# Turning x into the query layout, and splitting the first query weights, inside the cross K/V projection

## What was changed

The K/V stage is unrolled and gets eight PSUM banks. A group is now ordered V, V, then the eight K in a row, then the other six V. In groups 0 to 2, `lnT` (the normalised tile of x turned and split into its halves, 12 of 16 tiles) and the next group's context tiles stand between those V. The context halves lie in the last 512 columns of the buffers that hold the turned x. The statistics of x (`rstd`) are finished at the start. In group 3 the four chunks of the first query weights are loaded and split. The load order at the start is context tile 0, four weight chunks, context tiles 1 to 3, then the rest; ten chunks are split before the first V, the others between K steps. The last stores are waited for in the cross-attention, by the queue that reads them back. The prologue there makes four query products, each followed by one of the last four tiles of x.

```diff
-        ps = [ctx.enter_context(nc.psum_tensor(f"psK{n}", [P, 512], F32)) for n in range(4)]
+        ps = [ctx.enter_context(nc.psum_tensor(f"psK{n}", [P, 512], F32)) for n in range(8)]
...
-        steps = [("v", 0, 0), ("k", 0, 0), ("k", 1, 0), ("rope", 0, 0)]
-        for n in range(2, 8):
-            steps += [("k", n, 0), ("rope", n - 1, 0), ("v", n - 1, 0)]
-        steps += [("rope", 7, 0), ("v", 7, 0)]
-        steps += [("ct", t, 1) for t in range(4)]
...
+        def group(i):
+            out = [("v", i, 0), ("v", i, 1)]
+            for n in range(8):
+                out.append(("k", i, n))
+                if n:
+                    out.append(("rope", i, n - 1))
+            out += [("lnT", i, 0)] if i < 3 else []
+            for t in range(1, 4):
+                if i < 3:
+                    out.append(("ct", i + 1, t - 1))
+                out.append(("v", i, 2 * t))
+                if t == 1:
+                    out.append(("rope", i, 7))
+                if i < 3:
+                    out.append(("lnT", i, t))
+                out.append(("v", i, 2 * t + 1))
+                if i == 3:
+                    out.append(("wq", i, t - 1))
+            if i < 3:
+                out.append(("ct", i + 1, 3))
+            else:
+                out.append(("wq", i, 3))
+            return out
+
+        steps = [("ct", 0, t) for t in range(4)]
+        steps[1:1] = [("rstd", 0, 0)]
+        for i in range(GROUPS):
+            steps += group(i)
+        banked = [x for x in steps if x[0] in ("ct", "k", "v", "lnT")]
...
-        chunk_order = [("v", 2 * k) for k in range(KT)] + [("k", g) for g in range(3)]
-        chunk_order += [("v", 2 * k + 1) for k in range(KT)] + [("k", g) for g in range(3, G)]
+        chunk_order = [("v", 2 * k) for k in range(KT)] + [("v", 2 * k + 1) for k in range(KT)] + [("k", g) for g in range(G)]
...
+        BEFORE = {("v", 0, 0): range(0, 10)}
+        BEFORE.update({("k", 0, n): range(10 + n, 11 + n) for n in range(6)})
...
+            load_ctx(0, 0)
+            for c in range(4):
+                load_w(c)
+            for t in range(1, 4):
+                load_ctx(0, t)
+            for c in range(4, NCH):
+                load_w(c)
...
-            for r in range(2):
-                sp.wait_ge(s_ko[r].sem, s_ko[r].at(GROUPS, -1))
-                sp.wait_ge(s_vo[r].sem, s_vo[r].at(GROUPS, -1))
...
         # ScalarE
+                for c in BEFORE.get((kind, i, n), ()):
                     act.wait_ge(w_in[c % RING].sem, w_in[c % RING].at(0, c // RING))
-                    nc.scalar.activation(hi, st(c), ACT.Copy).then_inc(w_hi.sem, 1)
+                    nc.scalar.activation(chunks[c][2], st(c), ACT.Copy).then_inc(w_hi.sem, 1)
...
-                    act.wait_ge(s_vp.sem, s_vp.at(i, -1))
+                    if i > 0:
+                        done, event = (s_kp, 7) if n == 0 else (s_vp, 2 * n + 1)
+                        act.wait_ge(done.sem, done.at(i - 1, event))
...
+                if kind == "lnT":
+                    act.wait_ge(s_xp.sem, s_xp.at(i, n))
+                    nc.scalar.activation(tile_of(xt_h, (4 * i + n) * P), bank(kind, i, n)[:, :].rearrange("p (k t) -> p k t", k=KT),
+                                         ACT.Copy).then_inc(s_xh.sem, 1)
...
+                if kind == "wq":
+                    act.wait_ge(q_in[n].sem, q_in[n].at(0, 0))
+                    act.wait_ge(s_kp.sem, s_kp.at(3, 7))
+                    nc.scalar.activation(w1_h[:, n * 512:(n + 1) * 512], wq_st[:, n * 512:(n + 1) * 512], ACT.Copy).then_inc(q_hi.sem, 1)
...
         # VectorE
+                if kind == "lnT":
+                    v.wait_ge(s_xh.sem, s_xh.at(i, n))
+                    c = (4 * i + n) * P
+                    nc.vector.tensor_tensor(tile_of(xt_l, c), bank(kind, i, n)[:, :].rearrange("p (k t) -> p k t", k=KT),
+                                            tile_of(xt_h, c).bitcast(F32), ALU.subtract).then_inc(s_xl.sem, 1)
+                    if n < 2:
+                        ln(i, n + 2)
...
+                    if n in (5, 6) and i < 3:
+                        ln(i, n - 5)
...
+                if kind == "wq":
+                    v.wait_ge(q_hi.sem, q_hi.at(0, n))
+                    nc.vector.tensor_tensor(w1_l[:, n * 512:(n + 1) * 512], wq_st[:, n * 512:(n + 1) * 512],
+                                            w1_h[:, n * 512:(n + 1) * 512].bitcast(F32), ALU.subtract)
...
         # cross_attention, all engines
-            for kind, n in tiles_through(0, 4) + [("w", c) for c in range(RING)] + [("ready", 4)]:
-                prologue(kind, n)
             for h in range(HPG):
-
-                tiles = tiles_through(4 + 3 * h, 7 + 3 * h)
-                for at_, (kind, n) in enumerate(tiles):
-                    if at_ == (0 if eng is nc.tensor else 6):
-                        step(-1, "q", GROUPS, h, True)
+                step(-1, "q", GROUPS, h, True)
+                if h:
+                    step(-1, "rope", GROUPS, h - 1, True)
+                for kind, n in tiles_through(12 + h, 13 + h):
                     prologue(kind, n)
-                step(-1, "rope", GROUPS, h, True)
+            step(-1, "rope", GROUPS, HPG - 1, True)
             prologue("ready", TILES)
...
-            for c in range(RING):
-                load_w1(0, c)
+            for r in range(2):
+                sp.wait_ge(m["k_stored"][r].sem, m["k_stored"][r].at(GROUPS, -1))
+                sp.wait_ge(m["v_stored"][r].sem, m["v_stored"][r].at(GROUPS, -1))
             load_kv(0, 0)
```

More of the change, by code:

```diff
@@ L315, in build @@
         self_attention(nc, at, io, locals())
+        xtx_h, xtx_l = at("xtx_h", XT, [KT * T], F32R), at("xtx_l", XT + 32, [KT * T], F32R)
+        wq_h, wq_l = at("wq_h", WR, [KT * 512], F32R), at("wq_l", WR + 8, [KT * 512], F32R)
+        stage_x = at("stage_x", F0, [4 * 512], F32)
+        k_stored, v_stored = ([Signal(nc, outer, f"{n}_stored{r}", 4, 16) for r in range(2)] for n in "kv")
         cross_keys_values(nc, at, io, locals())
@@ L752, in cross_keys_values @@
     WR, XT, ER, F0 = m["WR"], m["XT"], m["ER"], m["F0"]
-    cosx, sinx, ident, kscr, vscr = m["cosx"], m["sinx"], m["ident"], m["kscr"], m["vscr"]
+    cosx, sinx, ident, kscr, vscr, xr, mv, rstd = (m[n] for n in ("cosx", "sinx", "ident", "kscr", "vscr", "xr", "mv", "rstd"))
+    s_ko, s_vo = m["k_stored"], m["v_stored"]
     wk_h = at("wkx_h", WR, [G * KT * P], F32R)
@@ L766, in cross_keys_values, with ctx_cols, tile_of @@
     vs = at("v_out", F0 + 28, [2 * 512], F32)
+    xn = at("xn_k", F0 + 32, [2 * D], F32)
+    def ctx_cols(t, k, first, n):
+        c = k * T + 3 * GT + first
+        return t[:, c:c + n]
+    def tile_of(t, first):
+        return t[:, :].rearrange("p (k t) -> p k t", k=KT)[:, :, first:first + P]
     with ExitStack() as ctx:
-        ps = [ctx.enter_context(nc.psum_tensor(f"psK{n}", [P, 512], F32)) for n in range(4)]
+        ps = [ctx.enter_context(nc.psum_tensor(f"psK{n}", [P, 512], F32)) for n in range(8)]
         def sig(name, per, step=1):
-            return Signal(nc, ctx, name, per, step, base=1)
+            return Signal(nc, ctx, name, per, step)
         w_in = [sig(f"k_w_in{r}", 0, 16) for r in range(RING)]
         w_hi, w_lo = sig("k_w_hi", 0), sig("k_w_lo", 0)
+        q_in = [sig(f"k_wq_in{r}", 0, 16) for r in range(KT)]
+        q_hi = sig("k_wq_hi", 0)
         c_in = [sig(f"ctx_in{t}", 1, 16) for t in range(4)]
@@ L778, in cross_keys_values @@
         s_rh, s_rl = sig("k_hi", 8), sig("k_lo", 8)
-        s_ko = [sig(f"k_stored{r}", 4, 16) for r in range(2)]
         s_vp, s_v = sig("v_psum", 8), sig("v_sbuf", 8)
-        s_vo = [sig(f"v_stored{r}", 4, 16) for r in range(2)]
+        s_xn, s_xp, s_xh, s_xl = sig("k_xn", 4), sig("k_xnT_psum", 4), sig("k_xT_hi", 4), sig("k_xT_lo", 4)
         norm = Rstd(nc, ctx, m, "k_ln")
         block = ctx.enter_context(nc.Block())
-        steps = [("v", 0, 0), ("k", 0, 0), ("k", 1, 0), ("rope", 0, 0)]
@@ new lines, in cross_keys_values, with bank, freed @@
+        steps = [("ct", 0, t) for t in range(4)]
[3 more added lines that the diff above has]
+        banked = [x for x in steps if x[0] in ("ct", "k", "v", "lnT")]
+        def bank(*use):
+            return ps[banked.index(use) % 8]
+        def freed(*use):
+            n = banked.index(use) - 8
+            if n < 0:
+                return None
+            kind, i, e = banked[n]
+            return {"ct": s_cl, "k": s_t1, "v": s_v, "lnT": s_xl}[kind], i, e
@@ L821, in cross_keys_values @@
                 chunks.append((src, 1, wv_h[:, cols], wv_l[:, cols]))
+        NCH = len(chunks)
         st = lambda c: stage[:, (c % RING) * 512:(c % RING + 1) * 512]
+        BEFORE = {("v", 0, 0): range(0, 10)}
+        BEFORE.update({("k", 0, n): range(10 + n, 11 + n) for n in range(6)})
         @block.sync
@@ L827, in _, with load_ctx @@
                 sp.sem_clear(signal.sem)
[L828 to L835, removed]
```

(159 more changed lines are left out.)

41 lines of the change are left out of this document (22 added, 19 removed).

## What the kernel has to compute

```python
x = x + _L0_attn_ref(_layernorm(x), ...)
x = x + _L0_xattn_ref(_layernorm(x), ctx_4096, ctx_4096, pos, mask, Wq, Wk, Wv, Wo)
x = x + _L0_ffn_ref(_layernorm(x), ...)

def _L0_xattn_ref(query, key, value, position_ids, src_mask, Wq, Wk, Wv, Wo):
    H, KVH, D = 32, 8, 128
    q = (query @ Wq).reshape(nb, q_len, H, D).transpose(0, 2, 1, 3)
    k = (key @ Wk).reshape(nb, q_len, KVH, D).transpose(0, 2, 1, 3)
    v = (value @ Wv).reshape(nb, q_len, KVH, D).transpose(0, 2, 1, 3)
    q = q * cos + _rotate_half(q) * sin
    k = k * cos + _rotate_half(k) * sin
    ...  # scores, mask, softmax, attn @ v
    return x @ Wo
```

## Where the time went without the edit

| | |
|---|---|
| time, median of 3 | 2191.48 us (2189.67 to 2194.64) |
| the profiled execution | 2195.95 us, span 2194.2 us |
| granted TensorE clock, mean | 0.922 |
| TensorE, VectorE, ScalarE, GpSimd busy | 85%, 71%, 46%, 32% |
| K/V stage, first to last instruction on TensorE | 549.1 to about 754.6 us |
| first transpose of x for the queries | 761.8 us |

### Profiler output for the unedited kernel

The page is one execution under the profiler, slowest core; times in us unless marked ns, Lnnn a source line. Parts: engine busy times, 40 slices in busy tenths (PEclk is TensorE's granted clock), DMA queues, the critical chain, the costliest instruction groups (busy, mean ns, idle before and its releaser), DMA issues. The chain is left out here.

```text
span 2194.2 us, 34736 instructions
## 1 busy us (share of the span) xinstructions
PE 1860.2 (85%) x12064; PEld 1443.2 (66%) x12064; DVE 1554.7 (71%) x2450; ACT 1016.5 (46%) x1805; POOL 694.4 (32%) x628
## 2 busy tenths in 40 slices
PE   3767676776899879999999999999999868999998
PEld 2555565655777657777777777677776645777776
DVE  6697888885544467777777777777778757676665
ACT  2555464643544343444444444434344245555554
POOL 0544343431111112222322222322222234444443
PEclk8878687876899879999999999999999989999999
DMA  6000000000532310111101110201010043000000
GB/s 195 1 2 1 2 1 2 1 1 7 167 105 105 106 44 25 39 38 38 38 29 38 38 38 14 62 10 53 24 38 20 1 153 117 20 1 20 1 19 20
DMA packets 76469, 89.71 MB, mean 41 GB/s; under 512 B 9936, under 2 KB 47952, under 8 KB 76240
## 3 DMA queue, kind: packets, MB, share of 16 engines
q1 hardware_dynamic: 71376, 86.85, 12.3%
q10 hardware_dynamic: 4992, 1.49, 0.3%
HBM read 67.34 MB, written 20.97 MB: 40 GB/s over the span
## 5 line engine op out<-in xcount | busy, mean ns | idle before, releaser
L1337 POOL TENSOR_TENSOR swx<-swx,sinx 128x512 f32<-128x512 f32 x128 | 170.9, 1335 | 361.5 <-ACT swx L1293 361.5
L1644 POOL TENSOR_TENSOR acc_f<-acc_f 128x512 f32<-128x512 f32 x112 | 177.5, 1585 | 227.0 <-DVE acc_f L1653 227.0
L105 PE MATMUL psX<-wo_h,ot_h 128*128 128x512 f32 x512 | 209.0, 408 | 37.7 <-DVE x_res L1413 37.7
L1653 DVE SCALAR_TENSOR_TENSOR acc_f<-psF,gu_s,acc_f 128x512 f32<-128x512 f32 x224 | 166.4, 747 | 97.9 <-ACT acc_f L1598 86.9
L105 PE MATMUL psX<-xtx_h,wq_h 128*128 128x512 f32 x512 | 215.1, 420 | 3.9 <-issue 3.9
L107 PE MATMUL psX<-xtx_h,wq_l 128*128 128x512 f32 x512 | 202.4, 395 | 0.0
L106 PE MATMUL psX<-xtx_l,wq_h 128*128 128x512 f32 x512 | 201.6, 394 | 0.0
L107 PE MATMUL psX<-wo_h,ot_l 128*128 128x512 f32 x512 | 199.9, 391 | 0.0
L106 PE MATMUL psX<-wo_l,ot_h 128*128 128x512 f32 x512 | 199.7, 390 | 0.0
L1301 ACT ACTIVATE q_h<-t1x 128x512 f16<-128x512 f32 x128 | 80.8, 631 | 238.4 <-DVE t1x L1369 238.4
L1346 POOL TENSOR_TENSOR pr_x<-pr_x,mx_x 128x512 f32<-128x512 f32 x64 | 66.7, 1043 | 356.7 <-DVE mx_x L1388 356.7
(11 more groups left out here) (199 smaller groups left out, 5270.9 us busy)
## 6 DMA issues: line engine op xcount, KB each, us to landing
v_scratch<-v_out SPq DMA_DIRECT2D x32, 256.0 KB, 2.2
k_scratch<-k_out SPq DMA_DIRECT2D x32, 256.0 KB, 2.4
stage_x<-in_wq SPq DMA_DIRECT2D x32, 256.0 KB, 2.8
k_x<-k_scratch SPq DMA_DIRECT2D x32, 256.0 KB, 3.4
v_x<-v_scratch SPq DMA_DIRECT2D x32, 256.0 KB, 3.5
stage_x<-in_wo SPq DMA_DIRECT2D x32, 256.0 KB, 3.1
x_res<-in_x SPq DMA_DIRECT2D x4, 1024.0 KB, 14.0
ctx_in<-in_ctx SPq DMA_DIRECT2D x16, 256.0 KB, 4.0
```

Source lines behind the costliest of these rows:

```text
L105: nc.tensor.matmul(out, wh, xh, start=first, stop=False)
L1337: nc.gpsimd.tensor_tensor(sw[:, o:o + GT], sw[:, o:o + GT], sinx[:, c:c + GT], ALU.mult).then_inc(s_t2.sem, 1)
L1644: nc.gpsimd.tensor_tensor(a, a, b, ALU.add).then_inc(s_sum.sem, 1)
L1653: nc.vector.scalar_tensor_tensor(half, bank(kind, n, k)[:, :], scale(n % R, side, k), half, ALU.mult, ALU.add).then_inc(s_d.sem, 1)
```

## A guess before measuring

TensorE was taken to set the pace, waiting at its gaps for the ACT-DVE chain. The terms 8 + 2.6 - 1.5 - 2.7 = +6 us gave 2197 us, range 2182 to 2207.

## On the chip

New time over old: 1.0054, so slower.

The changed kernel takes 2202.32 us (median of 5, 2200.72 to 2206.74) against 2191.48 us before: ratio 1.0054, 95% interval 1.0039 to 1.0069, so slower by 8.5 to 15.1 us. Where it grows is read from milestones, counted from the end of self-attention (the last statistics of x on VectorE, 543.73 us before and 541.95 us after, on an unchanged part of the program). "First product" is the first V, "to queries" the gap from the last V to the first TensorE instruction of the next stage, "prologue" from there to the first scores read by VectorE. Every row is rounded by itself.

A forecast was written before the change was run, and what follows sets the result against it.

The forecast's parts named there:

- The boundary between two groups of context rows goes: K/V stage: every group boundary idles TensorE 2.5 us at clock 0.91; removing it saves about 4.5 us in each of three groups.
- Eight K in a row: Groups 1 and 2: each K takes 3.9 us against 2.65 of TensorE, which waits; a group takes about 51 us, +1.3 twice.
- The other way, 2182 us: K/V stage and queries: add takes 0.7 instead of 1.38 us, gaps vanish, queries at full clock; chance of faster 0.24.
- Start and group 0, +8 us: K/V stage start: late context tiles delay the first product by 3 us, split weights make K 4.5 us each; together +8.
- The last group and the way to the queries, -1.5 us: Last group: V evictions end about 7 us behind TensorE; queries start 51 us after its beginning against 52.3 before: -1.5.
- The prologue, -2.7 us: Cross-attention start: four heads, each 2.7 to 5.3 us of product plus about 6 us of chain, then scores' 2.5: -2.7.

## Looking back

### Why the prediction was right, by two mis-sized steps that happened to cancel

The main cause first: the change moves twelve tiles of x and the splits of the first query weights out of the prologue of the cross-attention, but the prologue (from its first TensorE instruction to the first scores read) does not become shorter, 46.3 us against 45.2. In its new order VectorE normalises the next tile only behind the cosine term of the query product and the rope of the head before. In the prologue TensorE waits 18.0 us for four normalised tiles where it had waited 9.6 us for sixteen, and its clock falls: 0.65 granted on average against 0.73. With only that order changed, so that the tile is normalised before the product is evicted, the prologue took 27.3 us and the kernel 0.9953 of the time before. The moved work meanwhile costs its price in the K/V stage: with the order of the K/V stage alone changed and the tiles left where they were, the kernel took 0.9979 of the time before, and its last V ended 12.2 us earlier than in the changed kernel.

The prediction said 2197 us, slower by 5.5, as the likeliest case, with 2207 us as the upper bound; the kernel took 2202.3, slower by 10.8. So the direction and the range held, and the size was half of the measured one. Its steps:

- **The boundary between two groups of context rows goes, about 4.5 us in each of three groups.** Right, and a little less: with the order alone a group took 45.5 us against 49.6, so 4.1 us, and TensorE was busy 20.00 us of each 20 at full clock. A product of twelve matmuls took 2.72 us there, not the 2.65 of the prediction, which left too much of the group to the boundary.
- **Eight K in a row run at 3.9 us each behind TensorE, which waits 2.2 us for the first normalised tile and 1 us for the third, with a clock dip.** Right in mechanism and close in size: the chain runs at 3.8 us; TensorE waited 1.9 us for the first tile of both groups, and 0.3 and 0.2 us for the second and third of group 1 alone; the clock dipped in group 2 alone (0.91 over 20 us). The groups took 50.4 and 51.0 us for a forecast of 51, so +2.3 us for +2.6. What made it a loss is the tile of x in the group and not the row of K, which costs TensorE nothing when no tile waits behind it. Normalising the first two tiles of a group three K earlier did not help: the wait moved to the third tile, 2.9 us, and the kernel took 2203.15 us.
- **The other way, 2182 us, if the add is not held up by GpSimd and takes 0.7 us.** It did not occur: in the row of K the add took 1.28 us beside GpSimd's multiply for the next K, and 0.68 us where GpSimd had already finished. What a faster add would have given was not tried.
- **Start and group 0, +8 us.** Mis-sized: +4.6 us. The first product came 1.6 us later and not 3, since the last context tile was turned 12.0 us after the end of self-attention instead of 10.4. In group 0 TensorE waited 4.0 us for the K weights that are split between evictions, and a K took 4.3 us where it did, for a forecast of 4.5.
- **The last group and the way to the queries, -1.5 us.** Right: -1.7 us (its own terms, 51 against 52.3, give -1.3). V evictions wait for their two store buffers, the last one ends at 761.56 us, 3.2 us behind TensorE, and the last query weights are split behind it, until 763.4 us. So the query product starts 6.9 us after the last V although the stores are no longer waited for at that place; before it was 7.2.
- **The prologue, -2.7 us.** Mis-sized, and with the wrong sign: +1.1 us. The prediction had the right mechanism, a serial chain of about 6 us for each head, but took a mean between full and half clock for the products, 4 us each. They took 4.6, 5.5, 5.0 and 4.7 us, 19.8 in all for a forecast of 16, where the second and third took 3.0 us at full clock once the tile was normalised first. With TensorE kept busy by matmuls that nobody reads, and nothing else changed, the prologue fell from 46.3 to 38.2 us.

Those two errors, 3.4 us too much at the start and 3.8 too little in the prologue, cancel, and that is luck, as nothing ties the one to the other. So the +6.3 us that the traces show up to the first scores read meet the forecast's +6 by accident, and the timed +10.8 us lie inside the range with 5 us to spare.

The Trainium skill, "TensorE: Matmul & The Clock Gate", section "HAM oscillation — how this bites in real kernels", describes a loop in which the waits between bursts of matmuls throttle the clock again, so that every burst starts slow. The trace agrees: in the prologue, behind waits of 6.9, 2.9, 5.0 and 5.0 us, products took 4.6, 5.5, 5.0 and 4.7 us, against 3.0 at full clock. "SBUF — State Buffer", section "Who interferes with whom" in the Trainium skill, says that a VectorE instruction with two SBUF inputs contends with a GpSimd instruction that reads SBUF. The trace agrees: an add whose own operands had been complete since 626.88 us began at 629.95 us, GpSimd ended its multiply for the next K at 630.69 and the add ended at 631.23 us, 0.54 us later and 1.28 us after its start, where 0.68 us are enough beside an idle GpSimd.

What stays open: the medians differ by 10.8 us (interval 8.5 to 15.1), the traces by 6.3 us up to the first scores read, and the other 4.5 us were not assigned. From the first scores read to the end the traces of this study lie between 1387.2 and 1389.8 us, and where single executions differ was not settled. The division of the 12.2 us in the K/V stage is worked out from the traces and was not tried apart: 48 transposes at four in 0.48 us are 5.8 us, the waits for normalised tiles 4.4 us, and the remaining 2.0 us are not assigned; the stretch at a clock of 0.91 in group 2 may be part of them.

### What to carry to other kernels

Moving work out of a stage shortens it only if the chain that remains gets shorter: look for the instruction that releases the next one, and put it first in its engine's order when its inputs are there already. Here a normalisation of 0.54 us, whose inputs had been ready for a long time, stood behind 4.4 us of evictions. Putting it first took 19.0 us off the prologue in the traces, more than the 14.8 us that moving twelve tiles and the weight splits had cost. Where TensorE waits often in a short stage, count its products at half clock: the wait costs its own time and slows what follows it.

### What the runs showed of the hardware

TensorE time that is useless for the result can be worth having: 78 extra matmuls of 512 columns lifted the granted clock in the prologue from 0.65 to 0.95 and shortened it by 8.1 us. In the K/V stage a short wait sometimes left the clock of its 20 us window at 1.00 and sometimes not: in the changed kernel it was 1.00 over 640 to 660 us and 0.91 over 680 to 700 us, with waits of 1.91 and 1.90 us. With two tiles normalised earlier it was 1.00 in both windows with a wait of 2.9 us:

```profile
640.00:660.00 20.00, 17.12 (x86) 14.03 (x85) 13.74 (x18) 9.97 (x18) 5.17 (x4) 1.00 0.23 74
...
700.00:720.00 20.00, 17.10 (x86) 13.87 (x85) 12.22 (x18) 10.49 (x20) 2.59 (x2) 1.00 0.33 120
```

So the cost of a short wait differs from one place to the next, and not by its length alone.

A normalisation of a tile on VectorE, which has one tile as input and needs nothing from GpSimd, took 0.98 to 1.01 us in the changed kernel when it began during a GpSimd multiply and 0.54 us otherwise:

```profile
640.81 1.27 POOL L903 TENSOR_TENSOR swk<-swk,sinx 128x512 f32<-128x512 f32 x1 [2.52 <-ACT swk L931]
641.38 0.98 DVE L955 TENSOR_SCALAR xn_k<-x_res,mv,rstd 128x512 f32<-128x512 f32 x1
...
652.81 0.54 DVE L955 TENSOR_SCALAR xn_k<-x_res,mv,rstd 128x512 f32<-128x512 f32 x1
```
